# Edge pairs of layer 1: one 128-column matmul per visit in place of four 32-column tiles

## The edit

The four matmuls of a visit, one per head, each 32 weight columns by that head's 65 columns of the row, become one matmul of all 128 weight columns by all 260 columns of the row. It writes the blocks of one head's weights by another head's columns as well, and nothing reads those. The sums that are read, and the copy that reads them, stay as they were.

```diff
@@ -1290,11 +1290,8 @@
                 if m == 0:
                     wait_bank(("pair", p))
                     pe.wait_ge(s_pw, p + 1)
-                sums = bank_of(("pair", p))
-                for h in range(HEADS):
-                    r, c = slice(h * PW, (h + 1) * PW), slice(h * (CH + 1), (h + 1) * (CH + 1))
-                    ins = pe.matmul(sums[r, c], W1C[p % 2][m][:, r], slot_of(p)[0][:, m, c], start=(m == 0), stop=(m == PAIR - 1))
-                ins.then_inc(s_pv, 1)
+                pe.matmul(bank_of(("pair", p))[:, 0:W1T], W1C[p % 2][m], slot_of(p)[0][:, m, 0:W1T],
+                          start=(m == 0), stop=(m == PAIR - 1)).then_inc(s_pv, 1)
```

## The computation

```python
h = (x @ W).reshape(n, heads, ch)                  # heads 4, ch 64
e = leaky_relu(es[src] + ed[dst], 0.2)
w = jnp.exp(e - m[dst])
den = segment_sum(w, dst)
out = segment_sum(h[src] * (w / den[dst])[:, :, None], dst)
```

```python
logits = xt @ Wr + br                              # 8 experts, the best 2 of each node
h = gelu(einsum('end,edh->enh', xe, W1) + b1)      # 256 to 1024 to 256
y = einsum('enh,ehd->end', h, W2) + b2
```

## The kernel as it stood

| | |
|---|---|
| median of 3 runs | 1355.55 us (1353.0 to 1355.62) |
| the profiled execution: time, span | 1352.82 us, 1350.8 us |
| TensorE busy | 1157.8 us, 86% |
| VectorE busy | 850.3 us, 63% |
| ScalarE busy | 699.2 us, 52% |
| GpSimd busy | 701.2 us, 52% |
| mean granted clock of TensorE | 0.945 of full speed |
| chain that ended last | PE 49%, DVE 24%, issue 8%, DMA 8%, POOL 6%, ACT 4% |

### Profiler output for the unedited kernel

How to read it: one execution, slowest core, us unless ns; L and a number is a source line. 1 busy time by engine, 2 the same in 40 slices (tenths; PEclk the granted TensorE clock), 3 DMA queues, 4 the chain that set the end, 5 groups by cost and what they waited for, 6 DMA issues and landing times.

```text
span 1350.8 us, 24470 instructions
## 1 busy us (share of the span) xinstructions
PE 1157.8 (86%) x7697; PEld 817.6 (61%) x7698; DVE 850.3 (63%) x2522; ACT 699.2 (52%) x1859; POOL 701.2 (52%) x621
## 2 busy tenths in 40 slices
PE   3867998879889989958779887964999999999997
PEld 2655343334334434435557565744999999999996
DVE  8789898889799887635777787876222222222221
ACT  3778775857667767734344344423434344334432
POOL 1002877667678861027777777600454544554543
PEclk9879999989999989959899988977999999999999
DMA  5334545734734571163665666530325234223222
GB/s 164 100 101 128 151 125 144 184 82 120 201 112 107 158 187 28 50 227 103 182 203 143 202 183 191 151 123 5 95 37 159 39 96 101 39 65 69 33 35 28
DMA packets 137150, 157.03 MB, mean 116 GB/s; under 512 B 58935, under 2 KB 116504, under 8 KB 137064
## 3 DMA queue, kind: packets, MB, share of 16 engines
q0 software_dynamic: 33616, 73.02, 22.9%
q1 hardware_dynamic: 102888, 82.42, 19.9%
q10 hardware_dynamic: 560, 0.52, 0.2%
HBM read 121.19 MB, written 35.52 MB: 116 GB/s over the span
## 4 chain that ended last, share of the span: by engine, by line
PE 49%; DVE 24%; issue 8%; DMA 8%; POOL 6%; ACT 4%; POOLq 0%; DVEq 0%; SPq 0%; ACTq 0%
PE bank L1476 11%; PE bank L1468 11%; PE bank L1340 10%; PE bank L1419 6%; POOL arena L826 5%; DVE ring_a L1946 4%; DVE ohk L1688 3%; DMA arena<-rows,idx_e 3%; DMA out_x<-ring_a,si 2%; DVE ohs L1684 2%; ACT ring_a L1058 2%; PE bank L1296 2%; DVE st L1541 2%; PE bank L1389 2%; PE bank L1323 2%
## 5 line engine op out<-in xcount | busy, mean ns | idle before, releaser
L826 POOL DMA_INDIRECT arena<-rows,idx_e x365 | 406.3, 1113 | 260.4 <-issue 93.5
L1340 PE MATMUL bank<-ring_a,slots 128*65 128x384 f32 (+1 forms) x1000 | 350.6, 459 | 34.3 <-DVE ring_a L1946 28.7
L1058 ACT ACTIVATE ring_a<-vbb,slots 128x384 f32<-128x384 f32 x400 | 212.2, 605 | 9.7 <-DMA vbb<-v_rows 7.1
L1419 PE MATMUL bank<-h2t,ring_a 128*128 128x257 f32 x700 | 184.9, 412 | 36.4 <-DVE ring_a L2006 36.4
L1166 ACT ACTIVATE ring_a<-bank,cols 128x128 f32<-128x128 f32 x432 | 128.3, 371 | 158.0 <-PE bank L1468 157.6
L1946 DVE SCALAR_TENSOR_TENSOR ring_a<-ring_a,arena 128x1536 f32<-128x1536 f32 (+1 forms) x125 | 192.4, 1541 | 17.0 <-ACT ring_a L1058 10.3
L1340 PEld LDWEIGHTS bank<-ring_a,slots 128*65 128x65 f32 x1000 | 126.5, 143 | 113.8 <-issue 56.6
L1419 PEld LDWEIGHTS bank<-h2t,ring_a 128*128 128x128 f32 x700 | 136.6, 205 | 65.4 <-DVE ring_a L2006 44.7
L872 POOL DMA_INDIRECT gs<-gates,gk x54 | 51.2, 949 | 158.7 <-DVE gk L2098 143.7
L1468 PEld LDWEIGHTS bank<-ring_a,arena 128*128 128x128 f32 x1056 | 123.1, 192 | 1.7
L1468 PE MATMUL bank<-ring_a,arena 128*128 128x128 f32 x1056 | 123.2, 275 | 0.0
(11 more groups left out here) (306 smaller groups left out, 1632.0 us busy)
## 6 DMA issues: line engine op xcount, KB each, us to landing
counts_all<-arena SPq DMA_DIRECT2D x14, 800.0 KB, 9.0
arena<-counts_all SPq DMA_DIRECT2D x14, 800.0 KB, 7.3
arena<-in_L_ffn_W SPq DMA_DIRECT2D x8, 1024.0 KB, 7.4
vbb<-v_pairs SPq DMA_DIRECT2D x23, 320.0 KB, 4.2
arena<-rows,idx_e POOLq DMA_INDIRECT x365
XB<-general_sums SPq DMA_DIRECT2D x38, 130.0 KB, 3.5
vbb<-in_L_ffn_W SPq DMA_DIRECT2D x4, 1024.0 KB, 5.0
spare<-in_L_ffn_W SPq DMA_DIRECT2D x4, 1024.0 KB, 7.2
```

What stands on the lines that cost most here:

```text
L826: pool.indirect_dma_start(to[:, k, 0:width], None, table, bass.IndirectOffsetOnAxis(idx_e[:, m * PAIR + k:m * PAIR + k + 1], 0)).then_inc( ...
L1058: ins = act.activation(S1[q % SLOTS1][:, h * k * P:(h + 1) * k * P].rearrange("p (t n) -> p t n", n=P), (vb1 if b else vb0)[:, 0:k, h, :], ...
L1340: pe.matmul(bank[h][0:CH + 1, 0:w_], slots[:, s, h * (CH + 1):(h + 1) * (CH + 1)], S1[q % SLOTS1][:, h * w_:(h + 1) * w_], start=(s == 0), ...
L1419: ins = pe.matmul(bank[(j % 2) * 2 + i][:, 0:W2T], S2[q2 % SLOTS2][:, i * P:(i + 1) * P], h2t[:, s, 0:W2T], start=(s == 0), stop=(s == NT ...
```

## A guess before measuring

It took TensorE as the limit in about half of the dense steps, waiting for weights in the others. Of 29 us added, half on the path gives 15 us, plus a little for later copies and gathers: 1371 us, range 1360 to 1383.

## Measured

Slower: a run takes 0.77% more time than it did.

The changed kernel takes 1367.84 us (median of 10 runs, 1363.61 to 1368.9) beside 1355.82 us for the kernel before in the same comparison (10 runs, 1353.0 to 1361.91). Run against run the ratio is 1.0077, with a 95% interval of 1.006 to 1.0093: slower by 10.4 us (8.1 to 12.6); the two medians lie 12.0 us apart. The profiled execution's span is 1366.2 us.

What follows compares the result with a forecast made beforehand.

Steps and rivals of the forecast that it cites:

- What a visit cost before: Dense steps with a pair: three lone visits at 0.35 us and a double one at 0.50 us, 1.55 us on TensorE.
- What it costs now: Same steps: one matmul of 128 columns by 260 takes 0.435 us, loads hidden, no lead-in; five visits 2.18 us.
- The sum on TensorE: Dense steps, 142 to 535 us: 0.63 us more for each pair, 29 us of TensorE over 46 pairs.
- Half on the path: Dense steps: added time counts where TensorE limits, is absorbed where VectorE's weights come last; half on the path, 15 us.
- The way to the other side: Dense stretch: VectorE bounds nearly throughout, lead-in and switch cost more than shown; 1350 us; faster by over 0.2%: chance 0.07.

## Review

### Why the prediction was right

The forecast was 1371 us (1360 to 1383), slower, from 1355.55 us; the kernel takes 1367.84 us. By the ratio the change costs 10.4 us (8.1 to 12.6), where 15 us were forecast.

**The main cause.** The one wide matmul streams all 260 columns through TensorE, where four 32-column tiles streamed 65 columns each, side by side. In the stretch with the edge pairs TensorE is busy for 29 us more (358.9 to 387.9 us), in windows of 396.8 and 410.5 us. About half of that is hidden in waits that TensorE had anyway; the rest is the slowdown. The causes are separated by two runs. With four narrow tiles that each stream 260 columns the kernel was slower still, by 41 us, so the wide weights are not to blame. With the 128-column weights kept and four of five visits cut to 65 columns the stretch fell to 392.6 us, 18.0 us below that of the change, and TensorE's busy time in it to 351.1 us, below the 358.9 us of before.

**What a visit cost before** (forecast 1.55 us for the five of a pair): right. The medians over the trace are 0.253 us from a lone visit's start to the next matmul and 0.094 us of delay ahead of it, together 0.35 us; the double visit takes 0.366 us and the same delay, 0.46 us. That is 1.50 us for the five. The rest of the forecast's 1.55 us is some 0.05 us that the dense matmul directly behind a narrow visit takes more (0.790 us to the next visit, against 0.744 us behind another matmul), which the forecast had counted into the delay ahead of the double visit.

**What it costs now** (forecast 0.435 us each, 2.18 us for five, with loads hidden and no lead-in): right. The medians are 0.438 us alone and 0.877 us for two, which makes 2.19 us. It was taken from another float32 matmul of the kernel, 128 weight columns by 258, of which two records took 0.435 us.

**The sum on TensorE** (0.63 us for each of 46 pairs, 29 us): right. The median step with a pair grew by 0.60 us, and the busy time of the stretch by 29.0 us.

**Half on the path** (15 us of 29): near in size, wrong as a picture. In the profiled executions the stretch grew by 13.8 us, 47%. By the timed ratio 10.4 us arrived, 36%, so this term was sized a little too high. The forecast read from the chain, of which TensorE's lines held at least 41%, that TensorE is the limit in about half of the steps and waits for VectorE's weights, up to 1 us, in the others. The trace of before shows otherwise: TensorE was busy for 358.9 of the stretch's 396.8 us, and it waited for VectorE's weights in 12 of 86 steps (with waits of up to 2.9 us) and for anything in 23. Accordingly the cost was not absorbed in every second step with a pair: 38 of the 46 grew by 0.44 us or more. The 46 grew by 23.9 us together, and the 40 steps without a pair shrank by 10.1 us: 1.5 us of it is one step that ran at the lower clock in the trace of before alone, and the rest is mostly that TensorE arrived later and waited less. What absorbed the cost was 7.2 us of waits for VectorE and 7.6 us of waits for ScalarE's copies out of the banks, which the forecast did not name as a reserve. That the sum came near a half is in part luck. ScalarE waits longer for the pairs' sums (72.2 us in all, 49.0 before), and no lengthening of the end is seen from it.

**Half is not a constant.** What is hidden is an amount, TensorE's idle time, and it runs out. Busy time added in the stretch, against how much longer the stretch became:

| what the visits do | TensorE busier by | stretch longer by | share | idle left |
|---|---|---|---|---|
| three of five wide | 22.8 us | 8.4 us | 37% | 23.4 us |
| all wide (the change) | 29.1 us | 13.8 us | 47% | 22.6 us |
| narrow tiles, 260 columns | 66.3 us | 40.7 us | 61% | 12.4 us |
| wide, each done twice | 122.0 us | 91.8 us | 75% | 7.7 us |

With the waits of before (37.9 us idle) nearly used up, the step from the third row to the fourth added 55.7 us of work and 51.1 us of length. Each row is one trace, and the granted clock is 0.99, 0.98, 1.00 and 1.00 from top to bottom, against 0.98 before. The timed ratios (7.6, 10.4, 41 and 91 us slower) give the same order, 33%, 36%, 62% and 75%. The first two rows are not told apart: 7.6 us has an interval of 4.3 to 10.8 us. The share of the chain was thus a fair first guess for a small addition and would have been a bad one for a large one.

**What the forecast did not see.** It called the tiles cheap because they run side by side, and priced a visit as a whole. In fact the change trades two costs of about the same size. Per lone visit, start to next start with the delay ahead of it:

| | 65 columns streamed | 260 columns streamed |
|---|---|---|
| four tiles of 32 weight columns | 0.35 us (before) | 0.67 us |
| one tile of 128 | 0.17 us (four of five visits cut) | 0.44 us (the change) |

Streaming four times the columns costs 0.27 to 0.32 us, and merging the tiles gives back 0.18 to 0.23 us. For a lone visit the net is only 0.09 us. The larger part comes from the two visits that stand together at the end of a step: there the tiles pay their delay once, 0.46 us for both, and the wide ones 0.88 us. (With one tile of 128 and 65 columns streamed the two take 0.39 us, so merging alone gives back only 0.07 us there.) So of what a pair costs more, three lone visits make 0.27 us and this double one 0.42 us; the dense matmul directly behind a wide visit gives back about 0.05 us.

**The way to the other side** (the time falls to 1350 us, as VectorE hides the columns and the switch between tile forms costs more than the rows show): it did not happen. The net of a visit came out as the rows gave it, and TensorE's idle time took in some 15 of the 29 us, not all. VectorE did not bound the stretch nearly throughout, as TensorE waited for it in 12 of 86 steps.

The Trainium skill, "TensorEngine Tiling (Array Packing)", section "Key Properties", says that a change of tiling mode drains TensorE. The trace agrees as far as a delay goes: ahead of a narrow visit the start comes 0.416 us behind that of the last record of the dense matmul, against 0.322 us where the visit is wide. That the array is empty in between is not seen in the records, which overlap there. "TensorE: Matmul & The Clock Gate", section "Part 3: Packing small matmuls — row/col tiling", in the Trainium skill, says that matmuls at different tile positions run in the array at once. Here too: four tiles by 260 columns took 0.58 us, while one such matmul of full width takes 0.44 us.

**Not the clock.** The granted clock of the stretch is 0.98 before and after, and the two records of a dense matmul start 0.64 to 0.67 us apart instead of 0.32 us, the lower level of the clock, in 8 of 344 cases before and 7 after. They fall on different steps, though: in one step the lower clock cost the changed kernel some 3 us, and in another it cost the kernel before 1.5 us. So a microsecond or two of the 13.8 us can be the clock's, while the medians (a visit, and 0.60 us more for a step with a pair) are not made by it.

### What to carry to other kernels

Four narrow matmuls side by side in the array stream once; merged into one block matmul of which only the diagonal is read, they stream four times, and fewer instructions pay for that only while what the tile form costs (here 0.18 to 0.23 us for a lone visit) exceeds the added columns (here 0.27 to 0.32 us). Count a visit from start to start with the gap ahead of it, and once for visits that stand alone and once for visits that stand together, since the fixed cost differs between them. The part of added work that reaches the end is the work less the idle time of its engine that can still be used, so give it as an amount and not only as a share. Count the engine's waits one by one for that: the chain's share of other engines (here over half) does not say in how many steps the engine waits (here 12 to 23 of 86).

### What the runs showed that I had not expected

The tile form has a price beyond the gap ahead: a lone visit of four tiles by 260 columns takes 0.58 us from its start to the next, 0.14 us more than the same columns in one tile of 128 (0.44 us). With 65 columns the difference is 0.08 us (0.25 and 0.17 us). And 128-column float32 weights in front of short matmuls hardly show where such a matmul stands alone: with 65 columns streamed, a visit of two records took 0.17 us, though each of its two weight loads is recorded with some 0.19 us; so the loads overlap with each other or with the matmul ahead. Two such visits in succession took 0.39 us.

One more thing makes a single trace uncertain. In the changed kernel's trace TensorE waited 2.88 us for ScalarE at the switch to the next dense block, and the granted clock was 0.50 (1.2 GHz) from 242.0 to 246.5 us (L1337 is the dense matmul, L1293 the visit):

```profile
242.05 1.51 PE L1337 MATMUL bank<-ring_a,slots 128*65 128x384 f32 x2 [2.88 <-ACT spare L1013]
243.35 1.07 PE L1293 MATMUL bank<-arena,ring_a 128*128 128x260 f32 x2
```

The visit that starts at 243.35 us takes 0.87 us there (to 244.22) instead of 0.44 us, and the step 8.17 us. The same step took 4.58 us in the kernel before, so some 5.2 us were due with the added 0.63 us (an estimate). In the kernel before, a longer wait at the same place, 3.22 us, was followed by matmuls at the full clock (1.00 from 240.5 to 245.2 us). So the wait alone does not decide it, and what does is not shown. Such steps add spread to any single trace. That is a reason to take the size of the effect from the timed ratio (10.4 us) rather than from two profiled spans (15.4 us apart).
